# Attention of a gated cross-attention layer: context matmuls of a batch in one run, key folds regrouped and moved, reciprocal moved

### What does this kernel compute?

```python
q_hk = (hidden_q @ Wq.T).reshape(b, s, H, K)
q_big = jnp.einsum('bshk,hkq->bshq', q_hk, w_kc_q)
kv_rope = kv_c * cos[None] + _rotate_half(kv_c) * sin[None]
q_r = jnp.einsum('bshq,hqr->bhsr', q_big, W_qr)
k_r = jnp.einsum('bld,hdr->bhlr', kv_rope, W_kr)
scores = jnp.einsum('bhsr,bhlr->bhsl', q_r, k_r)
attn = jax.nn.softmax(scores, axis=-1)
ctx_c = jnp.einsum('bhsl,bld->bhsd', attn, kv_rope)
ctx_lat = jnp.einsum('bhsd,hkd->bshk', ctx_c, w_kc_kv)
out = ctx_lat.reshape(b, s, H * K) @ Wo.T
```

### What was edited?

The context matmuls of a batch run in one go instead of two halves: those of the pair's first batch in tile 6, those of its second batch in tile 2 of the next pair. Directly behind them, in the same tile, stands a fold: `fold_b` of the next pair in tile 2, `fold_r` of the pair after next in tile 6, so that `fold_r` is now two pairs ahead of the queries' use. `fold_f` multiplies both heads in one full-array matmul against a block-diagonal key matrix that the host lays out with zeros, instead of two matmuls of 64 rows each, and its result leaves PSUM in one copy. `fold_f`, `fold_a` and `queries` move one tile forward. On VectorE the reciprocal of tile i no longer stands at the end of tile i but behind the row maximum of tile i+1, right before the normalise that uses it; copies and splits follow the new places of the matmuls. The load of `raw_a` is 320 KB a pair instead of 288 KB, for the zeros.

```diff
--- before.py
+++ after.py
@@ -30,7 +30,7 @@
 EP = E // 2
 NP = EP + 1
 W1COLS = 2 * 2 * (R + HK)
-W2COLS = DC + 2 * DIM
+W2COLS = 2 * DC + 2 * DIM
 W3COLS = 2 * (DC + DIM)
 GU = NC * 2 * P
 FW = GU + DIM
@@ -360,10 +360,17 @@
                         act.wait_ge(s["small_loaded"], 48)
                         copy(gate_hl[:, :, 0, :], gate_raw[:, :, :], "gate_hi")
                         nc.scalar.activation(gain[:, :], gain_raw[:, :], ACT.Tanh).then_inc(s["gain_done"], 1)
-                    if not first and i in (1, 5):
-                        copy_ctx(t - 1, i // 4)
+                    if i == 2 and not last:
+                        fold_hi(t + 1)
+                    if i == 3:
+                        if not first:
+                            copy_ctx(t - 1, 1)
+                        if not last:
+                            copy_B(t + 1)
                     if i == 6 and not last:
                         q_hi(t + 1, 0)
+                    if i == 7:
+                        copy_ctx(t, 0)
                     exponentials(t, i)
                     if i >= 2:
                         copy_probT(t, i - 2)
@@ -373,17 +380,11 @@
                         first_weights_hi(i // 2 - 1)
                     if last and i in (3, 5):
                         make_pick(i // 2, i // 2)
-                    if not last:
-                        if i == 2:
-                            copy_B(t + 1)
-                        if i == 3:
-                            fold_hi(t + 1)
 
             pair(0, True, False)
             with act.Fori(1, HP - 1) as t:
                 pair(t, False, False)
             pair(HP - 1, False, True)
-            copy_ctx(HP - 1, 0)
             copy_probT(HP - 1, TILES - 2)
             copy_probT(HP - 1, TILES - 1)
             act.preload_act_table(ACT.Sqrt)
@@ -479,8 +480,8 @@
 
             def copy_F(t):
                 hold("F_made", t + 1)
-                v.tensor_copy(foldF[:, 0, :], bank[6][:, 0:DC]).then_inc(s["F_copied"], 1)
-                v.tensor_copy(foldF[:, 1, :], bank[7][:, 0:DC]).then_inc(s["F_copied"], 1)
+                v.tensor_copy(foldF[:, :, :],
+                              bank[6][:, 0:2 * DC].rearrange("p (h d) -> p h d", h=2)).then_inc(s["F_copied"], 1)
 
             def B_split_lo(t):
                 hold("B_hi", t + 1)
@@ -545,6 +546,7 @@
                     fold_lo(0)
             K_split_lo(0)
             q_lo(0, 0)
+            copy_rT(1)
             B_split_lo(0)
 
 
@@ -562,42 +564,42 @@
                 v.tensor_scalar(prob[i % 4][:, :], prob[i % 4][:, :], rinv[:, i:i + 1], None,
                                 ALU.mult).then_inc(s["normalised"], 1)
 
-            def pair(t, first, last):
+            def pair(t, first, last, ahead=True):
 
                 for i in range(TILES):
-                    early = i == 0
-                    if not early:
-                        row_max(t, i)
+                    if i == 1 and not last:
+                        copy_F(t + 1)
+                    if i == 7 and ahead:
+                        copy_rT(t + 2)
+                    row_max(t, i)
                     if i:
+                        invert(t, i - 1)
                         normalise(t, i - 1)
                     elif not first:
+                        invert(t - 1, TILES - 1)
                         normalise(t - 1, TILES - 1)
-                    if early:
-                        row_max(t, i)
                     if i == 0:
                         q_lo(t, 1)
                     if first and i == 1:
                         K_split_lo(1)
-                    if not first and i in (2, 5):
-                        ctx_split_lo(t - 1, i // 4)
-                    if not last:
-                        if i == 0:
-                            copy_rT(t + 1)
-                        if i == 1:
-                            copy_F(t + 1)
-                        if i == 3:
+                    if i == 2 and not last:
+                        fold_lo(t + 1)
+                    if i == 3:
+                        if not first:
+                            ctx_split_lo(t - 1, 1)
+                        if not last:
                             B_split_lo(t + 1)
-                        if i == 4:
-                            fold_lo(t + 1)
-                        if i == 6:
-                            q_lo(t + 1, 0)
-                    invert(t, i)
+                    if i == 6 and not last:
+                        q_lo(t + 1, 0)
+                    if i == 7:
+                        ctx_split_lo(t, 0)
 
             pair(0, True, False)
-            with dve.Fori(1, HP - 1) as t:
+            with dve.Fori(1, HP - 2) as t:
                 pair(t, False, False)
-            pair(HP - 1, False, True)
-            ctx_split_lo(HP - 1, 0)
+            pair(HP - 2, False, False, ahead=False)
+            pair(HP - 1, False, True, ahead=False)
+            invert(HP - 1, TILES - 1)
             normalise(HP - 1, TILES - 1)
 
 
@@ -757,17 +759,15 @@
 
                 hold("rT_copied", t + 1)
                 hold("raw_a_loaded", t * 16 + 16)
-                for h in range(2):
-                    last = mm(bank[6 + h][:, 0:DC], rT[R * h:R * h + R, :], raw_a[R * h:R * h + R, 0:DC],
-                              start=True, stop=True)
-                last.then_inc(s["F_made"], 1)
+                mm(bank[6][:, 0:2 * DC], rT[:, :], raw_a[:, 0:2 * DC], start=True,
+                   stop=True).then_inc(s["F_made"], 1)
 
             def fold_a(t):
 
-                hold("F_copied", 2 * t + 2)
+                hold("F_copied", t + 1)
                 for h in range(2):
                     for c in range(NC):
-                        at = DC + h * DIM + c * P
+                        at = 2 * DC + h * DIM + c * P
                         last = mm(bank[6][:, c * P + h * DC:c * P + (h + 1) * DC], raw_a[:, at:at + P],
                                   foldF[:, h, :], start=True, stop=True)
                 last.then_inc(s["A_made"], 1)
@@ -818,6 +818,7 @@
             hold("xlo1", NT)
             queries(0)
             fold_b(0, last_copied=False)
+            fold_r(1)
             transpose_keys(1)
             hold("k_lo", 1)
 
@@ -841,20 +842,16 @@
                                                ident)
                 last.then_inc(s["transposed"], 1)
 
-            def attend(t, b, chunks, free=True):
-
-                if chunks[0] == 0:
-                    hold("probT_copied", t * TILES + (b + 1) * 2 * NS)
-                    if free:
-                        hold("ctx_lo", t * B + b)
-                for c in chunks:
+            def attend(t, b, free=True):
+
+                hold("probT_copied", t * TILES + (b + 1) * 2 * NS)
+                if free:
+                    hold("ctx_lo", t * B + b)
+                for c in range(NL):
                     for h in range(2):
                         last = mm(bank[4][DC * h:DC * h + DC, 0:S], kv[:, b * NL + c, 0, :], probT[b][h][:, c, :],
                                   start=(c == 0), stop=(c == NL - 1))
-                if chunks[-1] == NL - 1:
-                    last.then_inc(s["attended"], 1)
-
-            first_half, second_half = range(NL // 2), range(NL // 2, NL)
+                last.then_inc(s["attended"], 1)
 
             def project(tt, pairs):
 
@@ -872,41 +869,44 @@
                 if p == HP - 1:
                     last.then_inc(s["out_made"], 1)
 
-            def pair(t, first, last):
+            def pair(t, first, last, ahead=True):
 
                 for i in range(TILES):
                     if not first or i >= 2:
                         hold("exp_made", t * TILES + i - 1)
                     scores(t, i, first)
-                    if not last and i == 0:
-                        fold_r(t + 1)
                     if i >= 2:
                         transposes(t, i - 2, free=not first or i >= 4)
                     elif not first:
                         transposes(t - 1, TILES + i - 2)
                     if not last:
+                        if i == 0:
+                            fold_f(t + 1)
                         if i == 1:
+                            fold_a(t + 1)
+                        if i == 4:
+                            queries(t + 1)
+                    if i == 2:
+                        if not first:
+                            attend(t - 1, 1)
+                        if not last:
                             fold_b(t + 1)
-                            fold_f(t + 1)
-                        if i == 2:
-                            fold_a(t + 1)
-                        if i == 5:
-                            queries(t + 1)
-                    if not first and i in (3, 4):
-                        attend(t - 1, 1, (first_half, second_half)[i - 3])
+                    if i == 6:
+                        attend(t, 0, free=not first)
+                        if ahead:
+                            fold_r(t + 2)
```

(17 more changed lines are left out.)

### Where does the old version spend its time?

How to read it: one execution, slowest core, us unless ns; L and a number is a source line. 1 busy time by engine, 2 the same in 40 slices (tenths; PEclk the granted TensorE clock), 3 DMA queues, 4 the chain that set the end, 5 groups by cost and what they waited for, 6 DMA issues and landing times.

```text
span 306.8 us, 5386 instructions
## 1 busy us (share of the span) xinstructions
PE 293.5 (96%) x1674; PEld 223.6 (73%) x1674; DVE 235.7 (77%) x485; ACT 158.9 (52%) x341; POOL 68.4 (22%) x48
## 2 busy tenths in 40 slices
PE   2898999999999999999999999999999999999994
PEld 2756766667676666677899678888888888888883
DVE  2678878788787878776667987778878788878783
ACT  2458777777777868788537323333223333223311
POOL 0800000000000000024120244434444433444400
PEclk9999999999999999999999999999999999999999
DMA  7932121212120300003110454444554544553101
GB/s 238 329 91 83 41 83 38 81 38 81 37 83 9 110 0 0 0 0 105 51 53 1 116 175 150 152 153 154 163 165 140 161 158 151 166 171 120 37 0 68
DMA packets 14427, 30.33 MB, mean 99 GB/s; under 512 B 2192, under 2 KB 2960, under 8 KB 14416
## 3 DMA queue, kind: packets, MB, share of 16 engines
q1 hardware_dynamic: 14416, 30.19, 32.0%
HBM read 29.52 MB, written 0.66 MB: 98 GB/s over the span
## 4 chain that ended last, share of the span: by engine, by line
PE 88%; DVE 5%; DMA 2%; ACT 2%; POOL 1%; issue 1%; SPq 1%; DVEq 0%; ACTq 0%; POOLq 0%
PE bank L934 29%; PE bank L985 14%; PE bank L852 10%; PE bank L840 9%; PE bank L832 7%; PE bank L833 4%; PE bank L794 4%; PE bank L870 3%; DMA ctx_sb<-in_ctx 2%; PE bank L771 2%; DVE nmax L553 1%; PE bank L752 1%; PE bank L782 1%; ACT prob L329 1%; DVE in_hi L694 1%
## 5 line engine op out<-in xcount | busy, mean ns | idle before, releaser
L252 POOL TENSOR_TENSOR ffn_lo<-ffn_raw,ffn_hi 128x768 fp32r<-128x768 f32 x33 | 61.5, 1863 | 205.9 <-ACT ffn_hi L287 205.9
L424 ACT ACTIVATE probT<-bank 128x512 f32<-128x512 f32 x32 | 19.1, 598 | 80.3 <-PE bank L934 80.3
L329 ACT ACTIVATE prob<-bank,nmax 128x512 f32<-128x512 f32 x64 | 44.1, 689 | 30.3 <-DVE nmax L553 30.1
L934 PE MATMUL bank<-nT_hi,ffn_hi 128*128 128x512 f32 (+1 forms) x144 | 54.5, 378 | 0.0
L934 PE MATMUL bank<-nT_lo,ffn_hi 128*128 128x512 f32 (+1 forms) x144 | 54.2, 376 | 0.0
L934 PE MATMUL bank<-nT_hi,ffn_lo 128*128 128x512 f32 (+1 forms) x144 | 54.2, 376 | 0.0
L553 DVE TENSOR_REDUCE nmax<-bank 128x1 f32<-128x512 f32 x64 | 44.0, 688 | 12.9 <-PE bank L833 11.1
L689 DVE TENSOR_TENSOR prob<-probT 128x512 f32<-128x512 f32 x29 | 45.4, 1566 | 2.1
L840 PE MATMUL bank<-con,prob 128*128 128x128 f32 x256 | 38.8, 274 | 1.0 <-DVE prob L562 1.0
L840 PEld LDWEIGHTS bank<-con,prob 128*128 128x128 f32 x256 | 31.0, 140 | 10.5 <-issue 1.5
L287 ACT ACTIVATE probT<-bank 128x512 f32<-128x512 f32 x64 | 37.8, 590 | 1.1 <-PE bank L840 1.1
(11 more groups left out here) (119 smaller groups left out, 402.5 us busy)
## 6 DMA issues: line engine op xcount, KB each, us to landing
ffn_raw<-in_w_experts SPq DMA_DIRECT2D x33, 384.0 KB, 3.5
probT<-routed SPq DMA_DIRECT2D x60, 128.0 KB, 2.9
raw_b<-in_w_fold_b SPq DMA_DIRECT2D x8, 320.0 KB, 3.1
raw_r<-in_w_fold_r SPq DMA_DIRECT2D x8, 288.0 KB, 2.9
raw_a<-in_w_fold_a SPq DMA_DIRECT2D x8, 288.0 KB, 2.9
x_sb<-in_x SPq DMA_DIRECT2D x2, 256.0 KB, 4.6
result<-fin SPq DMA_DIRECT2D x4, 128.0 KB, 1.8
con<-in_consts SPq DMA_DIRECT2D x1, 352.0 KB, 5.4
```

The source lines that it names most:

```text
L252: nc.gpsimd.tensor_tensor(ffn_lo[slot][:, :], ffn_raw[slot][:, :], ffn_hi[slot][:, :].bitcast(F32), ALU.subtract).then_inc(s["w_lo"], 1)
L329: nc.scalar.activation(prob[i % 4][:, :], bank[i % 2][:, :], ACT.Exp, bias=nmax[:, i:i + 1], accum_out=rsum[:, i:i + 1]).then_inc(s["exp_m ...
L934: last = mm(dst[:, cols], w, y[:, c, cols], start=(n == 0), stop=(n == 3 * NC - 1))
```

### What were the times without the change?

| | before |
|---|---|
| median of 3 runs | 309.27 us (309.23 to 309.63) |
| span of the profiled execution | 306.8 us, mean granted TensorE clock 0.998 of full speed |
| TensorE busy | 293.5 us (96%) |
| VectorE busy | 235.7 us (77%) |
| ScalarE busy | 158.9 us (52%) |
| GpSimd busy | 68.4 us (22%) |
| chain that ended last | TensorE 88%, VectorE 5%, DMA 2%, ScalarE 2% |

### What happened to the run time?

Run time went up by 4.4%.

The changed kernel takes 323.25 us (322.98 to 324.19, 4 runs) against 309.38 us (309.23 to 309.63, 4 runs) of the kernel before on the same chip: ratio 1.0445, 95% interval 1.0425 to 1.0466, 13.9 us slower.

A forecast was written before the change was run, and what follows sets the result against it. TensorE set the pace at 16.23 us a pair; afterwards VectorE's 15.4 us of work plus 2.4 us idle make 17.8 us, 1.6 us more, over about seven pairs 11 to 12 us: 320.5 us predicted, between 305 and 328.

The forecast's parts named there:

- TensorE's list gives back about 1.0 us a pair: TensorE's list: about five visits to half-width or half-row groups go, entering each costing 0.12 us and leaving about as much.
- The reciprocal before its normalise costs 0.33 us a tile, 2.3 us a pair: VectorE's list: the normalise starts 0.33 us after the reciprocal's end, today one tile in eight, then all: 7 x 0.33.
- VectorE idles about 1.2 us in each of the two long tiles, 2.4 us a pair: Tiles with sixteen joined context matmuls: the next row maximum waits some 3.4 us, against about 2.2 us of VectorE work.
- the forecast's 3.4 us for such a tile: Long tile: transposes and sixteen context matmuls, 0.53 + 2 x 1.02 us, plus two overlapping score matmuls of nearly 0.5 us.
- 15.4 + 2.4 = 17.8 us: One pair: about 15.4 us VectorE wants plus its idling in two tiles; 1.6 us more than 16.23 us.
- The way to a faster kernel, the waits hidden under the long groups, 302 us: VectorE's wait hides, TensorE stays the limit, seven pairs give back 1.0 us each: 302 us; chance of faster 0.24.

### Why was the prediction right, and where it was not?

The forecast was 320.5 us, slower by 11 to 12 us; the kernel took 323.25 us against 309.38, 13.9 us more.

The main cause: TensorE's shorter list became uneven. Before, the folds, the queries and the halves of the context matmuls stood between the tiles so that TensorE had work while VectorE made the row maximum, the reciprocal and the normalise of the tile that TensorE transposes next; a pair was 16.23 us of TensorE without a wait. After it, scores, transposes and nothing else stand in several tiles, about 1 us of work, while behind a long group (sixteen context matmuls and a fold) the rows that TensorE transposes next come 2.2 us after the scores made behind the group. VectorE's list puts the row maximum of those scores ahead of the normalise of the tile before, so the normalise waits for the group too. TensorE works its list in order and stands still 3.06 us a pair for normalised rows (2.44 us) and one copy (0.62 us), while in the two long tiles VectorE idles. The list itself fell from 16.23 to 15.0 us, and the pair grew to 18.06 us.

That TensorE waits for VectorE's chain was shown by cutting only the work in VectorE's row maximum and normalise to half the columns: the changed kernel fell from 323.25 to 314.04 us, its pair from 18.06 to 16.90 us, while the kernel before with the same cut took 307.88 instead of 309.28 us and kept its pair at 16.24 us. The cut does not remove the whole loss: 6.2 us lie between the two cut kernels, and 1.8 us of waits a pair are left in the changed one, 0.85 of them for the copy of a fold.

Point by point:

- *TensorE's list gives back about 1.0 us a pair.* Right; by the starts it was 1.2 us. Joining the context matmuls alone saved 0.6 us of list for two visits to half-width matmuls, about 0.3 us each. The Trainium skill, "TensorEngine Tiling (Array Packing)", Key Properties, says that a change of the tiling mode drains TensorE; the traces agree, with 0.53 us from four transposes to the next start when half-width matmuls follow and 0.36 us when full-array scores do. The forecast took 0.41 us for the latter, from transposes that themselves stand behind a half-width fold.
- *The reciprocal before its normalise costs 0.33 us a tile, 2.3 us a pair.* Wrong, and this is the step that failed. The gap in the trace of the kernel after is 0.04 us. The 0.33 us were read off the one tile where the loop over pairs jumps back to its start; where the kernel before enters that loop for the first time the gap is 0.05 us, and with the reciprocal moved back in the changed kernel 0.31 us stand at that edge even ahead of an instruction that needs nothing from it. With the reciprocal alone moved back the kernel took 325.07 us, no faster.
- *VectorE idles about 1.2 us in each of the two long tiles, 2.4 us a pair.* The mechanism was right, the size too small: VectorE's idle times in the pair after are 0.80 + 1.29 + 0.36 + 0.53 + 1.80 = 4.8 us. In the two long tiles it is 1.65 and 1.80 us, since the forecast's 3.4 us for such a tile left out the fold that stands behind each group, 0.53 us; another 0.80 and 0.53 us stand behind the queries and the third fold, which the forecast did not count. The two errors nearly cancel: 15.4 + 2.4 = 17.8 us was forecast, 13.3 + 4.8 = 18.1 us was measured. That short tiles leave TensorE waiting was foreseen; that the sum came so close was luck.
- *The way to a faster kernel, the waits hidden under the long groups, 302 us.* It did not come. In a long group VectorE does not even finish the tile it has. What its list has next, apart from a split or a copy, is the row maximum of scores that TensorE makes behind the group, and the normalise stands behind that: in the pair of the kernel after it began 2.7 us after its exponentials had ended (111.74 to 114.45 us), and VectorE idled for 1.80 us of them. Three of the four waits for rows, 2.11 of the 3.06 us, are of this kind, behind the two long groups and behind the queries. Whether a normalise ahead of the row maximum would hide them was not run.
- *Joining as the whole cause*, the theory after the result was seen, fell. Joined context matmuls alone in the kernel before cost 0.84 us a pair (316.42 us). All of the change without the joining still took 321.39 us, a pair of 17.69 us. With the folds and queries in their old tiles as well, but the folds that had filled tiles 0 and 1 beside the context matmuls, it took 317.72 us, a pair of 17.10 us. Each of these made TensorE's list about 0.6 us shorter and opened 1.4 to 2.1 us of waits.

Open: the block-diagonal key fold and the first fold two pairs ahead were not tried alone, nor the same shorter list with a transpose one tile further behind. Nor was the order in tile 0, where the change puts the row maximum ahead of the normalise of the pair before's last tile; the run at 317.72 us still had it, so its waits need not be the moved folds' alone. The last pair's 2.8 us were read from the trace only.

### What carries over to other kernels?

An in-order engine at 100% is not bound by the sum of its list alone: small jobs that stand between its main steps can be the cover for another engine's chain, and moving them together can shorten the list and uncover the chain, as it did here. Before regrouping, work out for each step how long the shortest stretch becomes and how long the other engine's chain from this stretch's input to the next one's is. To see whose chain it is, cut that chain's work in half in both kernels and leave the order alone. Then see whether the instruction waited for is held by its own inputs or by another one ahead of it in its engine's list. And before a gap is multiplied by the number of tiles, look at whether it stands at the edge of a loop.

### Not expected of the hardware

VectorE's normalise takes 0.49 us, but twice in the last pair of the kernel after it took over 1 us. The timeline of all engines there (L252 is GpSimd's subtraction for the experts' weights):

```profile
157.46 1.82 POOL L252 TENSOR_TENSOR ffn_lo<-ffn_raw,ffn_hi 128x768 fp32r<-128x768 f32 x1 [2.15 <-ACT ffn_hi L287]
...
158.43 1.13 DVE L564 TENSOR_SCALAR prob<-prob,rinv 128x512 f32<-128x512 f32 x1
...
159.71 0.63 PE L841 MATMUL bank<-con,prob 128*128 128x128 f32 x4 [1.32 <-ACT probT L287]
```

Both times, at 149.40 us (1.04 us) and here, the normalise began while GpSimd's subtraction ran and ended 0.28 us after it. The Trainium skill, "SBUF — State Buffer", Who interferes with whom, says that VectorE in a two-port mode and GpSimd lock each other out for a whole instruction; the trace agrees. In the kernel before no normalise took longer than 0.487 us; there GpSimd's subtractions in the last pair took 1.82, 2.10 and 2.09 us, and ahead of the two longer ones the normalise had begun first, by 0.08 us. With the usual 0.49 us the normalise at 158.43 would have ended 0.64 us sooner (an estimate), so a part of the last pair's 2.8 us is this and not the order of the lists. The row of TensorE names ScalarE as what ended its wait, but the normalise ended at 159.56 us, 0.15 us ahead of the transposes, which is the usual distance: with several semaphores the name is an inference.
